# A two-layer graph network on one core: one scatter into padded blocks sorted on the chip, the edge network inside the node loop

**Profile.** One profiled execution on the slowest core, in us unless ns is written; L12 is line 12 of the kernel. 1 busy time (PEld: TensorE's weight loads), 2 busy tenths in 40 slices (PEclk: granted clock), 3 DMA queues, 4 the chain that ended last, 5 costly groups with the idle time before them and its releaser, 6 DMA issues. The chain is left out here.

```text
span 3042.5 us, 59630 instructions
## 1 busy us (share of the span) xinstructions
PE 1678.5 (55%) x16412; PEld 1336.9 (44%) x16413; DVE 2065.2 (68%) x4430; ACT 659.0 (22%) x1238; POOL 1720.7 (57%) x1995
## 2 busy tenths in 40 slices
PE   2466662344430026666100699999997666666665
PEld 2344442233320014444100476667675555555565
DVE  8876773687760027677200587787887899999998
ACT  0021120122210002122000244444443222222221
POOL 7777777777777737777774111111111665565654
PEclk9855555555555555555555698888988677777777
DMA  2222222233320020000002011111111777777775
GB/s 62 63 59 63 59 67 61 87 102 104 107 88 13 13 93 13 12 13 12 13 13 96 19 29 31 29 31 29 31 31 40 165 172 163 164 163 166 165 165 112
DMA packets 503867, 221.92 MB, mean 73 GB/s; under 512 B 457012, under 2 KB 470650, under 8 KB 503578
## 3 DMA queue, kind: packets, MB, share of 16 engines
q1 hardware_dynamic: 316067, 140.61, 17.7%
q0 software_dynamic: 53248, 44.40, 6.4%
q10 hardware_dynamic: 134520, 36.58, 5.7%
HBM read 130.32 MB, written 90.66 MB: 73 GB/s over the span
## 5 line engine op out<-in xcount | busy, mean ns | idle before, releaser
L406 POOL DMA_INDIRECT by_node<-rows,idx_node x391 | 396.5, 1014 | 165.3 <-issue 127.1
L406 POOL DMA_INDIRECT by_lane<-rows,idx_lane x391 | 414.9, 1061 | 132.8 <-issue 127.0
L574 POOL DMA_INDIRECT xb<-in_x_dram,idx_src x392 | 393.4, 1004 | 131.3 <-issue 124.1
L1224 POOL DMA_DIRECT2D rows<-mlp_row x490 | 251.2, 513 | 282.1 <-PE ps L1298 170.8
L936 POOL COPY s_st<-sign_b 128x384 bf16 (+1 forms) x99 | 69.9, 706 | 579.0 <-ACTq L1098 527.0
L1298 PE MATMUL ps<-rows,work 96*128 96x64 bf16 x4704 | 234.6, 218 | 215.9 <-DVE work L1252 215.9
L1298 PEld LDWEIGHTS ps<-rows,work 96*128 96x128 bf16 x4704 | 214.3, 115 | 255.9 <-DVE work L1252 252.8
L448 PE MATMUL ps<-ident,h 128*128 128x128 f32 x588 | 137.0, 377 | 251.2 <-DVE h L433 251.2
L1038 PE MATMUL ps<-ident,a_st 128*96 128x128 f32 x792 | 133.6, 322 | 232.5 <-POOLq L942 230.4
L1252 DVE TENSOR_TENSOR work<-iota_n,near 96x1024 bf16<-96x1024 f32 x196 | 250.4, 1277 | 3.4
L330 PE MATMUL ps<-later,identh 128*128 128x512 f16 x200 | 124.2, 621 | 218.4 <-DVEq L281 218.4
(11 more groups left out here) (191 smaller groups left out, 4214.3 us busy)
## 6 DMA issues: line engine op xcount, KB each, us to landing
rows<-message SPq DMA_DIRECT2D x784, 36.4 KB, 2.1
rows<-in_x_dram SPq DMA_DIRECT2D x97, 256.0 KB, 3.4
out_dram<-rows ACTq DMA_DIRECT2D x97, 256.0 KB
mlp_row<-v_row SPq DMA_DIRECT2D x97, 194.0 KB
message<-m_row SPq DMA_DIRECT2D x48, 388.0 KB
rows<-mlp_row POOLq DMA_DIRECT2D x490, 36.4 KB, 2.6
x_of_src<-xb SPq DMA_DIRECT2D x49, 256.0 KB
xb<-x_of_src SPq DMA_DIRECT2D x49, 256.0 KB, 2.7
```

Of the source, the lines that this page charges most:

```text
L406: nc.gpsimd.indirect_dma_start(out=table, out_offset=bass.IndirectOffsetOnAxis(ap=index[0:parts, t:t + 1], axis=0), in_=rows[0:parts, t, : ...
L574: nc.gpsimd.indirect_dma_start(out=xb[b][:, k, :], out_offset=None, in_=x, in_offset=bass.IndirectOffsetOnAxis(ap=idx_src[:, g * GT + k:g ...
L1224: pool.dma_start(chunk[b][0:CH, 1, k0 + k, :], mlp_row[bass.ds(pool.snap(at[k]), CH), :]).then_inc(own_loaded[b], 16)
```

**Old kernel.**

| | us |
|---|---|
| median of 3 runs (3036.16 to 3050.74) | 3036.75 |
| profiled execution, its own time | 3044.12 |
| profiled execution, span | 3042.5 |
| busy: VectorE / GpSimd / TensorE / ScalarE | 2065.2 / 1720.7 / 1678.5 / 659.0 |

**Computes.**

```python
def _L0_gnn_ref(feat, src, dst, edge_weight, W_neigh, b_neigh, W_self):
    msg = feat[src] * edge_weight[:, None]
    agg = jax.ops.segment_sum(msg, dst, num_segments=feat.shape[0])
    return agg @ W_neigh + b_neigh + feat @ W_self.T

def _L1_gnn_ref(x, edge_index, edge_attr, u, batch, W1, b1, W2, b2):
    row = edge_index[0]                      # src
    seg_sum = jax.ops.segment_sum(edge_attr, row, num_segments=N)
    seg_max = jax.ops.segment_max(edge_attr, row, num_segments=N)
    cnt = jax.ops.segment_sum(ones, row, num_segments=N)
    seg_mean = seg_sum / jnp.maximum(cnt, 1.0)
    seg_max = jnp.where(cnt > 0, seg_max, 0.0)
    h = jnp.concatenate([seg_sum, seg_max, seg_mean, u[batch]], axis=1)   # 97 columns
    return jax.nn.relu(h @ W1 + b1) @ W2 + b2

h = jnp.maximum(_layernorm(x), 0.0)
x = x + _L0_gnn_ref(h, src, dst, edge_weight, W_neigh, b_neigh, W_self)
x = x + _L1_gnn_ref(h_of_x, stack([src, dst]), edge_attr_32, u, zeros, W1, b1, W2, b2)   # uses edge_attr, not h
```

**Change tried.** The edge attribute rows are scattered once, by the window of `src`, into `by_win`: 96 padded slots for each of 784 windows, filled with zeros before. The rank for it (49 groups) starts each window's count at 0 and needs no count ahead. From the tenth message step on, every fifth step, seven batches of 112 windows are sorted within each window by VectorE (eight largest at a time), which gives a slot order and flags for each window. Messages are made straight from the gathered rows of x, which are no longer stored and read back. The norm of the nodes and the self term, as "node" steps (98), run beside the rank, two to each group from the ninth group on, and the 16 left over run among the 49 message ("edge") steps; their sum x + self goes to DRAM. The window loop now holds the edge network: for eight windows it loads the block of slots, order and flags, TensorE permutes the rows, VectorE scans them, TensorE and ScalarE run W1, relu and W2 for every slot, and a 0/1 matrix adds the last slot of each node to the message sums in PSUM. Windows with more than 96 edges are handled behind the loop, as before for chunks over 96, by a new slower path.

```diff
...
         ROWS = E + P + 48
-        by_lane = dram("by_lane", [P, NT, RE])
-        by_node = dram("by_node", [P, NT, RE])
+        by_win = dram("by_win", [SL * NWP + P * NT, RE])
         message = dram("message", [2 * ROWS, RM])
-        x_of_src = dram("x_of_src", [P, NT, D])
-        mlp_row = dram("mlp_row", [ROWS, RM])
+        slot_d = dram("slot_d", [NWP, SL], BF16)
+        flag_d = dram("flag_d", [3, NWP, SL])
         spare = dram("spare", [16, 1])
         starts_d = dram("starts_d", [2, LANES], I32)
+        s0_d = dram("s0_d", [WG * GT * P, D])
         ident = sb("ident", [P, P])
...
+            spread(0)
+            spread(1)
+            for g in range(MG):
+                chain(g)
+                same_of(g)
+                if g >= 1:
+                    place(g - 1)
+                if g + 2 < MG:
+                    spread(g + 2)
+                beside(g)
+                tallied(g)
...
+        LAG = 4
+        NODES_AHEAD = 7
+        def steps_of():
+            beside = {g: [] for g in range(MG)}
+            todo = deque(("node", j) for j in range(WG))
+            for g in range(FIRST_BESIDE, MG):
+                for _ in range(2):
+                    beside[g].append(todo.popleft())
+            left, tail = len(todo), []
+            for g in range(MG):
+                tail.append(("edge", g))
+                while todo and (MG - 1 - g) * left < len(todo) * (MG - 1):
+                    tail.append(todo.popleft())
+            assert not todo
+            return beside, tail
...
+                def gather(g):
+                    if g >= RX:
+                        pool.wait_ge(ln["centred"], step_of["edge", g - RX] + 1)
+                    for t in range(g * GT, min(g * GT + GT, FT + 1)):
                         nc.gpsimd.indirect_dma_start(
+                            out=xg[g % RX][:, t % GT, :], out_offset=None, in_=x,
+                            in_offset=bass.IndirectOffsetOnAxis(ap=idx_src[:, t:t + 1], axis=0)).then_inc(x_here[g % RX], 16)
+                def scatter(t):
+                    parts = P if t < FT else TAIL
+                    nc.gpsimd.indirect_dma_start(
+                        out=by_win, out_offset=bass.IndirectOffsetOnAxis(ap=idx_win[0:parts, t:t + 1], axis=0),
+                        in_=rows[0:parts, t, :], in_offset=None).then_inc(win_sent, 16)
                 pool.wait_ge(made["srcs"], 1)
+                for g in range(EARLY):
+                    gather(g)
+                pool.wait_ge(zeroed, 16 * ZC)
+                pool.wait_ge(loaded["attr"], 16 * (-(-FT // (4 * GT)) + 1))
+                pool.wait_ge(made["rows"], 1)
+                for t in range(FT + 1):
+                    if t % GT == 0:
+                        pool.wait_ge(r_win["idx"], t // GT + 1)
+                    scatter(t)
+                for g in range(EARLY, MG):
+                    gather(g)
...
+                dve.sem_inc(made["c0"], 1)
+                def centre(n):
+                    kind, g = steps[n]
+                    b = n % 2
+                    if kind == "node":
+                        dve.wait_ge(xs_here[g % XR], 16 * (g // XR + 1))
+                        rows_x = xs[g % XR]
                     else:
+                        dve.wait_ge(x_here[g % RX], g // RX * 16 * GT + 16 * min(GT, FT + 1 - g * GT))
+                        rows_x = xg[g % RX]
+                    if n >= 2:
+                        dve.wait_ge(ln["h"], n - 1)
+                    own(nc.vector.tensor_reduce(stat[b][:, 0, :], rows_x[:, :, :], AX, ALU.add))
+                    own(nc.vector.tensor_scalar(stat[b][:, 1, :], stat[b][:, 0, :], 1.0 / D, None, ALU.mult))
+                    nc.vector.tensor_tensor(xc[b][:, :, :], rows_x[:, :, :], wide(stat[b][:, 1, :]),
+                                            ALU.subtract).then_inc(ln["centred"], 1)
+                def spread_of(n):
+                    dve.wait_ge(ln["squared"], n + 1)
+                    nc.vector.tensor_reduce(stat[n % 2][:, 3, :], sq[:, :, :], AX, ALU.add).then_inc(ln["summed"], 1)
+                def scale_of(n):
+                    kind, g = steps[n]
+                    b = n % 2
+                    dve.wait_ge(ln["root"], n + 1)
+                    if kind == "node":
+                        nc.vector.reciprocal(stat[b][:, 2, :], stat[b][:, 3, :]).then_inc(ln["scale"], 1)
+                    else:
+                        own(nc.vector.reciprocal(stat[b][:, 2, :], stat[b][:, 3, :]))
+                        own(nc.vector.tensor_tensor(stat[b][:, 2, :], stat[b][:, 2, :], ew[:, g * GT:g * GT + GT], ALU.mult))
+                        dve.wait_ge(ln["h"], n)
+                        if n >= 2:
+                            dve.wait_ge(ln["hT_ps"], n - 1)
+                        nc.vector.scalar_tensor_tensor(h[b][:, :, :], xc[b][:, :, :], 0.0, wide(stat[b][:, 2, :]),
+                                                       ALU.max, ALU.mult).then_inc(ln["h"], 1)
+                def keep(n):
+                    kind, g = steps[n]
+                    dve.wait_ge(ln["out"], n + 1)
+                    if kind == "node":
+                        nc.vector.tensor_tensor(xs[g % XR][:, :, :], xs[g % XR][:, :, :],
+                                                o_node[:, :].rearrange("p (k c) -> p k c", c=D), ALU.add).then_inc(ln["kept"], 1)
+                        return
+                    b = g % 2
+                    if g >= 2:
+                        dve.wait_ge(msg_out[b], 16 * (g // 2))
+                    nc.vector.tensor_copy(m_row[b][:, :, KEY], dst_f[:, g * GT:g * GT + GT])
+                    split(own, parts_of(m_row[b][:, :, 0:KEY]), m_of[b][:, :].rearrange("p (k c) -> p k c", c=D),
+                          rest[:, :, :]).then_inc(ln["kept"], 1)
+                def step(n):
+                    centre(n)
+                    if n >= LAG:
+                        keep(n - LAG)
+                    if n >= 1:
+                        scale_of(n - 1)
+                    spread_of(n)
...
+                def sort_batch(n):
+                    b = n % 2
+                    f = flags[b]
+                    dve.wait_ge(srt["k_ps"], n + 1)
+                    own(nc.vector.scalar_tensor_tensor(left[0][:, :], k_ps[b], float(P), iota_n[0:SB, 0:SL], ALU.mult, ALU.add))
+                    dve.sem_inc(srt["taken"], 1)
+                    for r in range(SL // 8):
+                        eight = order[:, 8 * r:8 * r + 8]
+                        own(nc.vector.max(eight, left[r % 2][:, :]))
+                        if r < SL // 8 - 1:
+                            own(nc.vector.match_replace(left[1 - r % 2][:, :], eight, left[r % 2][:, :], -1.0))
+                    if n >= 2:
+                        dve.wait_ge(order_out[b], 32 * (n // 2))
...
+                def load(g):
+                    b = g % RING
+                    if g >= RING:
+                        pool.wait_ge(w["pp"], g - RING + 1)
+                        pool.wait_ge(w["u"], g - RING + 1)
+                    pool.dma_start(a_in[b][0:SL, :, :], win_rows[:, g * GT:g * GT + GT, :]).then_inc(a_loaded[b], 16)
+                    pool.dma_start(s_in[b][:, :], slot_d[g * GT:g * GT + GT, :].rearrange("w s -> (w s)").unsqueeze(0)
+                                   .to_broadcast([SL, GT * SL])).then_inc(a_loaded[b], 16)
+                    for q in range(4):
+                        two = flag_d[:, g * GT + 2 * q:g * GT + 2 * q + 2, :].rearrange("f w s -> f (w s)")
+                        pool.dma_start(f_in[b][DE * q:DE * q + DE, :, :],
...
+                def permute(g):
+                    dve.wait_ge(a_loaded[g % RING], nth(g) * (16 * 6))
+                    if g >= 1:
+                        dve.wait_ge(w["pp"], g)
+                    nc.vector.tensor_scalar(perm[:, :], s_in[g % RING][:, :], row_n[0:SL, 0:1], None,
+                                            ALU.is_equal).then_inc(w["perm"], 1)
+                def scans(g):
+                    f = f_in[g % RING]
+                    data = ps[pp_bank][:, 0:2 * SL]
+                    dve.wait_ge(w["pp"], g + 1)
+                    if g >= 1:
+                        dve.wait_ge(w["z"], g)
+                    summed = own.note(nc.vector.tensor_tensor_scan(sums[:, :], f[:, 0, :], data, 0.0, ALU.mult, ALU.add))
+                    topped = own.note(nc.vector.tensor_tensor_scan(tops[:, :], f[:, 1, :], data, 0.0, ALU.min, ALU.max))
+                    dve.wait_ge(own.sem, summed)
+                    nc.vector.tensor_tensor(means[:, :], sums[:, :], f[:, 2, :], ALU.mult).then_inc(w["u"], 1)
+                    dve.wait_ge(own.sem, topped)
+                def select(g):
+                    if g >= 2:
+                        dve.wait_ge(w["o_ps"], g - 1)
+                    nc.vector.tensor_tensor(sel[g % 2][:, :, :], iota_n[0:SL, :].unsqueeze(1).to_broadcast([SL, GT, P]),
```

(175 more changed lines are left out.)

1540 lines of the change are left out of this document (769 added, 771 removed).

**Outcome.** Change in run time: -40.4%.

The changed kernel takes 1812.97 us (median of 8 runs, 1809.49 to 1815.53) against 3044.6 us; the ratio is 0.5957, 95% interval 0.5947 to 0.5966. The profiled execution took 1809.45 us, its span is 1807.6 us.

The account below looks back on a forecast made before the run. The prediction took GpSimd's serial chain to bound the time ahead of the loop, 1,120 us, and VectorE with some waiting the loop, 785 us at 8 us a group; with 20 us around it, 1,925 us, range 1,820 to 2,110.

Parts of the forecast that it names:

- Up to the loop, one chain on GpSimd of 1,120 us: Ahead of the window loop: set-up, 64 early gathers, 391 scatters, 327 gathers and the last messages in series, together 1,120 us.
- some delay: Ahead of the loop: two node steps and the rank on VectorE come close to the 11 us of eight scatters.
- the pace of the old kernel all the way up to the loop: Old kernel before its window loop: GpSimd's indirect DMAs pace it, 1.44 us a scatter tile, 1.34 us a gather tile.
- VectorE 7.6 us a group, with waits 8 us; the loop 785 us and 20 around it: Window loop: VectorE's masks, scans and other operations take 7.6 us a group, 8 with waiting; 785 us, plus 20 around it.
- the 805 forecast: Window loop: 785 us at 8 us a group, and 20 us around it.
- the 0.4 us of waiting: Window loop: some waiting lifts VectorE's 7.6 us a group to the 8 us taken.
- TensorE 8.4 us a group, partly at once: Window loop: TensorE's matmuls priced in a row, 2.4, 3.6 and 2.4 us, make 8.4 us a group, partly at once.
- The 3.6 us for the twelve W1 matmuls: Window loop, TensorE: twelve fp32 matmuls of 192 columns priced at 3.6 us a group.
- The way to a slower kernel, engines in turn and TensorE at the lower clock: Window loop: engines run in turn, TensorE at lower clock, 26.6 us a group, about 3,730 us in all; slower 0.02.

**Why the direction was right and the time too high.**

The main cause of the gain is that two serial pieces went: a second scatter pass over GpSimd and a stage for the edge network. With a second scatter put back the kernel took 2279.91 instead of 1812.97 us, so the dropped scatter is worth 467 us. The edge stage took 646 us of its own; in the loop the network costs 150 us, since without it the loop kernel still took 1662.95 us, held by the sync queue's message loads at 5.55 us a group. The loop's length stayed (690 us before, 696 after) because the norm and the self term had left it: without the network it took some 545 us (an estimate, 696 less 150). That this move made the room is worked out from these lengths; no run puts the norm back into the loop. Moved ahead of the loop, the norm and the self term cost 53 us there, since without them the kernel took 1760.39 us.

- *Up to the loop, one chain on GpSimd of 1,120 us.* The loop began at 1,111 us, so the length was nearly right, but by luck: the mechanism was wrong. With half the gathers left out, some 260 us of GpSimd's work, only 11 us came off; with the node steps (norm and self term) left out, 288 us of VectorE's work, 53 us came off. VectorE's chain sets this stretch, and GpSimd's, with its 782 indirect DMAs, measured 1,058 us, 53 behind. The second scatter bears this out: it held GpSimd for 519 us, which with the 1,058 us makes 1,577, and the loop then began at 1,576 us. The prediction had seen that the node steps bring VectorE near GpSimd, and allowed only for some delay. It also called GpSimd's DMAs the pace of the old kernel all the way up to the loop; in the edge stage GpSimd was busy 102 of 646 us and TensorE 587.
- *VectorE 7.6 us a group, with waits 8 us; the loop 785 us and 20 around it.* This is the step that failed in the number: VectorE as the engine that sets the step fits the groups at full clock, but its price was too high. A group took 6.81 us at full clock and 6.87 on the mean, the loop 696 us, 109 us less than the 805 forecast; that is nearly all of the 112 us by which the time was missed, and the measured 1,813 us lies 7 us under the range's lower end of 1,820. The largest part is that the step isn't the sum of the records. Their mean lengths come to 7.31 us, but eight of the eleven start some 0.08 us before the one ahead of them ends, 0.64 us a group; the loop before showed it too, where VectorE's records add up to 6.93 us a group in a step of 6.82. The next part is the records: 7.31 against 7.6 us, since the permutation mask took 0.61 us instead of the 0.96 that the rate of the other masks gave, and the masks 1.22 instead of 1.28 each, while the two scans took a little more (1.07 against 0.96). And of the 0.4 us of waiting 0.2 came: over the middle of the loop VectorE waited 12.4 us for ScalarE and 4.1 us for TensorE in 73 groups.
- *TensorE 8.4 us a group, partly at once.* It had 5.1 us of records a group at full clock (edge rows 0.86, W2 1.55, messages 0.91, W1 1.26 and permutation 0.54). The 3.6 us for the twelve W1 matmuls was a misreading: the row that it came from has 784 records for 392 fp32 matmuls, two for each, so that by this row they would have come to 7.2 us. They took 1.26 us, since four row groups work at the same time: all in one row group they took 8.04 us at half clock, and the kernel 2509.9 us. The Trainium skill says in TensorEngine Tiling (Array Packing), Key Properties, that different tiles can execute in parallel; the trace agrees. The Trainium skill gives in TensorE: Matmul & The Clock Gate, "Why this matters for your kernels", 3.07 times for four tiles of 32 rows at once with 512 columns; here, with 192 columns, 8.04 us against twice 1.26 us, an estimate for half clock, make 3.2.
- *The way to a slower kernel, engines in turn and TensorE at the lower clock.* It did not come. The lower clock is real: with W1 in one row group TensorE stood at a granted clock of 0.50 and a group took 14.1 us, with TensorE busy throughout and not in turn with the others. That is still not slower than the kernel before.

What holds the loop is shown in part. VectorE was busy 481 of 500 us, yet a mask of 1.21 us left out of 96 groups brought 7 us. The groups with TensorE at full clock did get shorter, from 6.81 to 6.44 us, but no further, for behind VectorE stands a chain from group to group of 6.43 us, read from the trace: VectorE's last of the three bf16 parts of the edge network's rows, the edge rows and W2 on TensorE, VectorE's subtraction, ScalarE's copy, VectorE's remainder and message mask, and the last part again. A step grows from 6.43 to 8.24 us just where edge rows and W2 go from 2.4 to 4.2 us. With the mask left out, 20 of 93 groups ran at half clock, and the mean over the loop was 6.84 us, against 6.87. The DMA engines are excluded: with the flags loaded for four groups only, their share was 0.73 instead of 0.92, and the kernel took 1807.49 us, as without that change (1805.96). Why TensorE's clock falls in every fourth or fifth group once VectorE is relieved stays open: W2 put first (1807.75 us) and 16 fewer matmuls a group (1805.45 us) did not change it. That the chain can be broken for a gain was not shown.

**What to carry to other kernels.**

Price a stage that is folded into a loop by what the loop's limit still has free, and make room on that engine first: here the norm went to a stretch where GpSimd's indirect DMAs took most of the time anyhow, so that its 288 us on VectorE cost 53 us, and the edge network took its place. When two engines' chains are nearly equally long, a right total says nothing on which of them holds; leave out work of each by itself. Take a loop's step from starts in a trace where there is one, since a sum of record lengths counts overlaps twice, and count the records of one instruction before pricing by them. And check in the trace of every such run whether TensorE's clock stayed, since a step that gets shorter can be given back by it.

**What the runs showed of the hardware that was not expected.**

- Twelve fp32 matmuls of 32 rows and 192 columns took 1.26 us in four row groups at full clock, and 8.04 us in one at half clock.
- TensorE's granted clock was 0.96 in the middle of the changed loop, at steps of 6.81 us with a TensorE idle time of up to 2.2 us in each, and 0.89 when the step was 6.43 us and that idle time up to 1.8 us, 8.24 us in the groups at half clock; with 16 fewer matmuls a group it was 0.83 to 0.86. With TensorE busy through 1,200 us (W1 in one row group) it was 0.50.
- VectorE's tensor_scalar that compares 768 bf16 elements with a scalar and writes fp32 took 0.61 us; the two-operand compare of 1024 took 1.22 us.
- One scatter of 391 indirect DMAs from GpSimd, put back beside the first, held it for 519 us: 1.33 us each, of which 1.0 is busy.
